# New order of one unit's work on all engines: half-row matmuls next to half-column ones, output projection two units later

### Which function is being tuned?

```
B, T, D = 4, 256, 256;  H, DK, M = 16, 128, 64
q, k = rope(x @ Wq.T), rope(x @ Wk.T);  v = x @ Wv.T;  g = x @ Wg.T
s   = clip(x @ Ws1.T @ Ws2.T + bs2, -32, 32)        # per head: T x M slots
es  = exp(s);  enz = exp(-cumlogsumexp(s, axis=T))
A   = tril(q @ k.T * DK**-0.5)
qv  = softmax(enz * (A @ es))
W2  = tril((qv * enz) @ es.T)
o   = W2 @ v
o_g = o * rsqrt(mean(o*o) + eps) * g_norm_weight * silu(g)
x   = layernorm(x + o_g @ Wo.T)
```

### Which lines change?

The order of each engine's list within a step changes, and the semaphores with it. On TensorE token_weights, carried_outputs and outputs move from the end of their own step into the next one, around slot_scores and carried_state; project_out moves from unit u - 1 to u - 2, directly behind scores; project_vg does tile 1 first; turn_scores goes ahead of project_k and turn_probs next to turn_outputs. ScalarE, VectorE and GpSimd get new orders that go with it; on GpSimd the root of the mean square (inverse_root) and the subtractions low_wo (b = 1) and low_q (b = 2) now stand between rotate_q and rotate_k. The state's PSUM tile moves to the bank of project_vg's tile 1. First step, last step and the tail follow. No operation is added or taken away.

```diff
@@ -157,7 +157,7 @@
         ps_q, ps_k, ps_s = ps[:, 0, :], ps[:, 1, :], ps[:, 0, :]
         ps_vg = ps[:, 2:4, :]
         ps_aw = ps[:, 4:6, 0:384]
-        ps_state = ps[:, 4, 384:512]
+        ps_state = ps[:, 3, 0:DK]
         ps_p, ps_ok, ps_qet = ps[:, 6, 0:256], ps[:, 6, 256:512], ps[:, 6, 0:256]
         ps_ogt = ps[:, 7, :]
...
+        def tiles_done(n, tt):
+
+            return TT * n + (tt + 1 if n == 0 else TT - tt)
...
                     after(pe, ve_sc, n)
+                    if n > 1:
+                        pe.wait_ge(ve_cum, n)
                     if b == 0:
                         pe.wait_ge(w_q, p + 1)
...
-                    after(pe, ac_val, TT * (n - 1) + tt + 1)
-                    after(pe, ac_th, TT * (n - 1) + tt + 1)
-                    after(pe, ve_gate, TT * (n - 1) + tt + 1)
+                    if n > 0:
+                        pe.wait_ge(ac_val, tiles_done(n - 1, tt))
+                        pe.wait_ge(ac_th, tiles_done(n - 1, tt))
+                        pe.wait_ge(ve_gate, tiles_done(n - 1, tt))
+                    if tt == 1:
+                        after(pe, ac_state, n)
                     if tt == 0:
                         after(pe, ve_og, n - 1)
                         after(pe, ac_sq, n - 1)
...
                 def scores(u):
-                    after(pe, ve_wt, 2 * u)
+                    after(pe, ve_wt, 2 * (u - 1))
...
@@ -373,7 +382,9 @@
 
                     b = u % B
                     after(pe, ac_state, u)
-                    pe.wait_ge(ac_val, TT * u + 1)
+                    pe.wait_ge(ac_val, TT * (u + 1))
+                    pe.wait_ge(ac_th, tiles_done(u, 1))
+                    pe.wait_ge(ve_gate, tiles_done(u, 1))
...
                     b = u % B
                     pe.wait_ge(ve_qet, u + 1)
                     pe.wait_ge(ac_state, u + 1)
+                    if u < LAST:
+                        pe.wait_ge(ve_at, 2 * (u + 1) + 2)
...
@@ -404,9 +417,9 @@
                 def carried_outputs(u):
 
                     if u < LAST:
-                        pe.wait_ge(ac_val, TT * (u + 1) + 1)
-                        pe.wait_ge(ac_th, TT * (u + 1) + 1)
-                        pe.wait_ge(ve_gate, TT * (u + 1) + 1)
+                        pe.wait_ge(ac_val, tiles_done(u + 1, 0))
+                        pe.wait_ge(ac_th, tiles_done(u + 1, 0))
+                        pe.wait_ge(ve_gate, tiles_done(u + 1, 0))
                         after(pe, ac_ogh, u)
                         after(pe, ve_ogl, u)
...
+                        else:
+                            pe.wait_ge(ve_qet, u + 2)
...
@@ -554,26 +570,27 @@
 
                 def step(u):
                     scores(u)
+                    if u > 1:
+                        project_out(u - 2)
                     project_q(u + 1)
+                    token_weights(u - 1)
+                    carried_outputs(u - 1)
                     if u == 1:
                         pe.wait_ge(s1_full, 1)
                     slot_scores(u)
                     carried_state(u)
+                    outputs(u - 1)
+                    turn_scores(u)
                     project_k(u + 1)
-                    turn_scores(u)
                     if u == 1:
                         pe.wait_ge(s1_ok, 6)
                     slots(u + 1)
+                    project_vg(u + 1, 1)
+                    turn_probs(u)
                     turn_outputs(u - 1)
                     project_vg(u + 1, 0)
-                    turn_probs(u)
-                    project_vg(u + 1, 1)
                     if u == LAST - 1:
                         turn_x1(0)
-                    token_weights(u)
-                    carried_outputs(u)
-                    project_out(u - 1)
-                    outputs(u)
 
...
                 def last_step():
                     scores(LAST)
+                    project_out(LAST - 2)
                     memory_scores(0, 0)
+                    token_weights(LAST - 1)
+                    carried_outputs(LAST - 1)
                     slot_scores(LAST)
                     carried_state(LAST)
-                    turn_outputs(LAST - 1)
+                    outputs(LAST - 1)
                     turn_scores(LAST)
                     memory_scores(0, 1)
                     turn_probs(LAST)
-                    project_out(LAST - 1)
+                    turn_memory(0, [0])
+                    turn_outputs(LAST - 1)
                     token_weights(LAST)
                     carried_outputs(LAST)
-                    turn_memory(0, [0])
+                    project_out(LAST - 1)
                     outputs(LAST)
...
@@ -616,8 +634,8 @@
                     step(u)
                 last_step()
                 turn_memory(0, [1])
+                turn_x1(1)
                 readout(0)
-                turn_x1(1)
...
                 def step(u):
                     p, b = divmod(u, B)
-                    square(u - 1)
                     off_diagonal(u)
-                    gate_tanh(u, 1)
                     if b == 1:
                         if u == 1:
                             act.wait_ge(gn_ok, 1)
                         split_wo(p)
                     swap_q(u + 1)
-                    values(u, 1)
                     copy_state(u)
                     if b == 2 and p + 1 < PAIRS:
                         split_q(p + 1)
+                    square(u - 1)
                     exp_scores(u)
+                    swap_k(u + 1)
+                    exp_slots(u + 1)
                     if b == 2 and p + 1 < PAIRS:
                         split_ws2(p + 1)
                     outputs_turned(u - 1)
-                    gate_tanh(u + 1, 0)
-                    values(u + 1, 0)
-                    swap_k(u + 1)
-                    exp_slots(u + 1)
+                    gate_tanh(u + 1, 1)
+                    values(u + 1, 1)
                     square_sums(u)
                     if u in W2_UNITS:
                         split_w2(W2_UNITS.index(u))
+                    gate_tanh(u + 1, 0)
+                    values(u + 1, 0)
                     if b == 2 and p + 1 < PAIRS:
+                        split_k(p + 1)
                         split_vg(p + 1)
-                        split_k(p + 1)
...
@@ -1215,50 +1238,47 @@
                 def step(u):
                     p, b = divmod(u, B)
                     causal_scores(u)
-                    mean_square(u - 1)
+                    gates(u, 1)
+                    gates(u, 0)
+                    if u > 1:
+                        accumulate(u - 2)
                     if u == LAST - 1:
                         moments_x1(0)
                     times_cos(u + 1, ps_q, qcos, pe_q, po_qr, ve_qcos)
+                    causal_weights(u - 1)
                     scaled_scores(u)
-                    gated(u - 1)
                     max_scores(u)
+                    if u == LAST - 1:
+                        norm_x1(0)
+                    mean_square(u - 1)
                     times_cos(u + 1, ps_k, kcos, pe_k, po_kr, ve_kcos)
                     clip(u + 1)
-                    gates(u, 1)
+                    gated(u - 1)
+                    cumulate(u + 1)
+                    slot_weights(u)
                     if 4 <= u < 4 + B:
                         mask_row(u - 4)
                     if u == 8:
                         any_valid()
-                    if u == LAST - 1:
-                        norm_x1(0)
-                    slot_weights(u)
-                    low_outputs(u - 1)
-                    gates(u + 1, 0)
                     if b == 2 and p + 1 < PAIRS:
                         low_ws2(p + 1)
-                    causal_weights(u)
+                    low_outputs(u - 1)
                     if u == LAST - 1:
                         x1_turned(0)
-                    cumulate(u + 1)
                     inverse_sums(u + 1)
...
@@ -1414,26 +1438,27 @@
                     p, b = divmod(u, B)
                     if b == 3 and p + 1 < PAIRS:
                         low_vg(p + 1)
-                    inverse_root(u - 1)
                     if u == LAST - 1:
                         root(0, var1, root1, t_var1, t_root1)
+                    q_times_sin(u + 1)
+                    rotate_q(u + 1)
+                    inverse_root(u - 1)
                     if b == 1:
                         low_wo(p)
-                    q_times_sin(u + 1)
                     if b == 2 and p + 1 < PAIRS:
                         low_q(p + 1)
-                    rotate_q(u + 1)
                     rotate_k(u + 1)
+                    if u in W2_UNITS:
+                        low_w2(W2_UNITS.index(u))
                     if b == 2 and p + 1 < PAIRS:
                         low_k(p + 1)
-                    if u in W2_UNITS:
-                        low_w2(W2_UNITS.index(u))
                     if u == LAST - 1:
                         low_w1(0)
 
                 def last_step():
```

(95 more changed lines are left out.)

### Where does the old version spend its time?

One profiled execution on the slowest core, in us unless ns is written; L12 is line 12 of the kernel. 1 busy time (PEld: TensorE's weight loads), 2 busy tenths in 40 slices (PEclk: granted clock), 3 DMA queues, 4 the chain that ended last, 5 costly groups with the idle time before them and its releaser, 6 DMA issues.

```text
span 511.3 us, 11430 instructions
## 1 busy us (share of the span) xinstructions
PE 500.5 (98%) x3754; PEld 438.6 (86%) x3754; DVE 413.8 (81%) x880; ACT 327.2 (64%) x974; POOL 279.5 (55%) x282
## 2 busy tenths in 40 slices
PE   8899999999999999999999999999999999999995
PEld 7788888888888888888888888888888867889895
DVE  5778888888888888888888888888888988777575
ACT  5676767666767676767676767676767562725633
POOL 2676756675767575756585758565856561022020
PEclk9999999999999999999999999999999999999999
DMA  8491200020002000200020002000000000000001
GB/s 287 182 426 74 89 2 22 1 88 2 22 2 90 1 22 0 89 1 22 2 88 2 22 2 89 1 21 2 2 1 3 1 0 2 2 0 22 22 1 41
DMA packets 6169, 22.36 MB, mean 44 GB/s; under 512 B 608, under 2 KB 2144, under 8 KB 4576
## 3 DMA queue, kind: packets, MB, share of 16 engines
q1 hardware_dynamic: 5840, 21.38, 11.6%
q10 hardware_dynamic: 272, 0.26, 0.2%
HBM read 20.59 MB, written 1.05 MB: 42 GB/s over the span
## 4 chain that ended last, share of the span: by engine, by line
PE 91%; issue 3%; POOL 2%; DVE 2%; DMA 1%; SPq 1%; ACT 1%; POOLq 0%; ACTq 0%; DVEq 0%
PE ps L291 54%; PE ps L356 5%; PE ps L367 3%; PE ps L426 3%; PE ps L434 3%; PE ps L425 3%; PE ps L357 3%; PE ps L401 3%; PE ps L492 2%; PE ps L515 2%; PE ps L416 1%; PE ps L402 1%; PE ps L391 1%; PE ps L385 1%; PE ps L369 1%
## 5 line engine op out<-in xcount | busy, mean ns | idle before, releaser
L656 ACT ACTIVATE rot<-ps 64x256 f32<-64x256 f32 x190 | 85.1, 448 | 42.5 <-DVE rot L945 39.8
L291 PE MATMUL ps<-xh,wh 128*128 128x256 f32 x256 | 78.0, 305 | 0.7 <-DVE wl L1032 0.7
L1364 POOL TENSOR_TENSOR rot<-rot,con 128x256 f32<-128x256 f32 x64 | 47.5, 742 | 51.0 <-ACT rot L656 51.0
L291 PE MATMUL ps<-xh,wl 128*128 128x256 f32 x256 | 72.5, 283 | 0.0
L291 PE MATMUL ps<-xl,wh 128*128 128x256 f32 x256 | 72.3, 282 | 0.0
L1373 POOL TENSOR_TENSOR rstd<-ss,con 128x4 f32<-128x4 f32 x32 | 32.6, 1018 | 61.4 <-DVE ss L1006 61.3
L975 DVE RECIPROCAL enzT<-cum 128x256 f32<-128x256 f32 x32 | 56.1, 1753 | 1.1
L291 PE MATMUL ps<-wh,xh 128*128 128x512 f32 x128 | 55.7, 435 | 0.3 <-POOL wl L1396 0.3
L291 PEld LDWEIGHTS ps<-xh,wh 128*128 128x128 f32 x256 | 48.9, 191 | 6.2 <-issue 5.3
L1368 POOL TENSOR_TENSOR rot<-rot 128x256 f32<-128x256 f32 x64 | 47.3, 739 | 8.5
L685 ACT ACTIVATE ee<-ps,nmx 128x64 f32<-128x64 f32 x128 | 38.4, 312 | 20.8 <-DVE nmx L987 20.7
(11 more groups left out here) (153 smaller groups left out, 1500.2 us busy)
## 6 DMA issues: line engine op xcount, KB each, us to landing
wraw<-w_pairs SPq DMA_DIRECT2D x7, 1088.0 KB, 5.0
woraw<-wo_pairs SPq DMA_DIRECT2D x8, 256.0 KB, 2.7
ctxf<-ctx_feat SPq DMA_DIRECT2D x1, 2048.0 KB, 7.7
ctxt<-ctx_tok SPq DMA_DIRECT2D x1, 2048.0 KB, 12.3
acc<-x_tok SPq DMA_DIRECT2D x1, 1024.0 KB, 8.4
w1raw<-w SPq DMA_DIRECT2D x1, 1024.0 KB, 14.2
w2s<-w SPq DMA_DIRECT2D x1, 1024.0 KB, 16.6
wraw<-w_pairs SPq DMA_DIRECT2D x3, 256.0 KB, 4.8
```

What stands on the lines that cost most here:

```text
L291: mm = pe.matmul(o, a, b, start=first and n == 0, stop=last and n == len(ops) - 1)
L656: return act.activation(o, i, ACT.Copy)
L1364: po.tensor_tensor(ksin[:, c], swk[:, c], sin, ALU.mult).then_inc(po_ksin, 1)
```

### What were the times without the change?

| | before |
|---|---|
| time, median of 3 runs | 512.89 us (512.58 to 513.39) |
| profiled execution | 513.07 us, span 511.3 us |
| TensorE busy | 500.5 us (98%) |
| VectorE, ScalarE, GpSimd busy | 413.8, 327.2, 279.5 us |
| TensorE in the chain that ended last | 91% |
| all waits of TensorE that the trace names | under 6 us, none over 1.2 us |
| granted clock | 0.998 |

### Faster or slower?

Slower: a run takes 5.2% more time than it did.

| | before | after |
|---|---|---|
| time, median | 512.82 us | 539.27 us (539.10 to 539.97, 4 runs) |
| ratio, 95% interval | | 1.0515 (1.0502 to 1.0528) |
| span of the profiled execution | 511.3 us | 537.6 us |
| TensorE busy | 500.5 us (98%) | 504.8 us (94%) |
| first scores of unit 1 to those of unit 31 | 28.84 to 414.21: 385.4 us | 26.32 to 435.75: 409.4 us |

A forecast was written before the change was run, and what follows sets the result against it. TensorE was taken as the loop's bound at 12.86 us a unit; steps of 13.1 and 14.0 us, 13.6 on average, 0.7 above before, gave 21 us over 30 steps, taken as 17: 530 us, range 507 to 539.

The forecast's parts named there:

- TensorE's own work falls: Loop on TensorE: fewer type changes save about 0.3 us, one tile shape change less about 0.1, leaving some 12.4 us.
- From outputs to turn_outputs: Within a unit: 3.5 us of matmuls beside a chain of about 4.2 us through gated, so TensorE waits 0.7 us.
- Weight subtractions ahead of rotate_k: GpSimd, two units of four: a 1.28 us subtraction between power and rotate_k makes scores another 0.9 us late.
- The first wait hides the second: From project_k to second head's scores: 5.0 us chain against about 4.5 us lead, hidden by the 0.7 us wait before turn_outputs.
- the allowance at the end: Total over 30 steps: 21 us taken as 17, because GpSimd's spans are rough and the tail may win a little.

### Why was the prediction right in its main mechanism and too low in its time?

**The main cause.** The slowdown is waiting of TensorE in the loop on two chains through the other engines, beside which the new order leaves too few matmuls. One ends in gated, for which turn_outputs waits, the other in the rotation of k, for which scores wait. With both cut (inverse root and half of k's rotation left out) and the small weight subtractions moved out of the way, the same TensorE order took 511.04 us, 0.31% less than the 512.87 us before; with them it takes 539.27. From the first scores of unit 1 to those of unit 31 the two differ by 26.7 us. The forecast was 530 us, range 507 to 539.

**TensorE's own work falls: right, smaller than said.** The prediction took 0.4 us off a step for three changes from float32 to float32r less and one change of tile shape less. With no waits the step measured 12.55 us against 12.80: 0.25 us. The price of one change of type, 0.08 to 0.10 us, held. The 0.1 for the tile shape was not seen: outputs now stand behind half-column matmuls, and their first two start 0.32 us apart where it was 0.22 behind project_out. In the changed kernel the first half-row matmul of token_weights starts 0.20 us behind the last of project_q, whose matmuls otherwise start 0.12 us apart. The Trainium skill, page "TensorEngine Tiling (Array Packing)", section "Key Properties", says that changing the tiling mode drains TensorE. The 0.08 us are in keeping with that; no run takes the change of shape by itself.

**From outputs to turn_outputs: right in size, but another path ended last.** Predicted were a chain of 4.2 us (squares, mean_square, root, gated) beside 3.5 us of matmuls and a wait of 0.7. In the changed kernel turn_outputs starts 4.24 us after outputs are through (210.61 to 214.85), in nearly every step of the loop. In the kernels without this wait it starts after 3.60, so the wait is 0.64. Steps with this wait alone are 13.24 us, predicted 13.1. The root did stand 0.25 us behind rotate_q, but it was through 0.17 us before gated started. Gated came right behind the cosine product of k and clip on VectorE, and that product waits for project_k. The two paths end so close together that the predicted 4.2 came out, which is in part luck. Which of them is worth what, no run separates: in the run without the root gated was also moved ahead of the cosine product.

**Weight subtractions ahead of rotate_k: right.** Predicted were scores 0.9 us later in half of the units and steps of 14.0 us. Measured: steps of 13.90, 0.66 us above the others. With the two subtractions, low_wo and low_q, moved away, those steps fell to 13.24 to 13.54 and the time to 531.69 us.

**"The first wait hides the second": right, and stronger than the waits' list lets one think.** With the wait at turn_outputs removed alone (root left out, gated moved forward) the time stayed at 539.12 us, because the wait at scores grew from 7.1 to 22.4 us in the list. Removing it with the subtractions out of the way gave nothing either (531.29 against 531.69). Moving gated forward made the second chain 0.08 us a step longer, which hides at most some 2.4 us. With the wait for k's rotation cut as well, the time fell to 515.58 us. Each chain alone holds the step, at 13.24 or 13.3 us; the longer one sets it, and their costs don't add. In most steps both hang on project_k: the rotation needs the cosine product of k, and gated stands behind it on VectorE.

**The step that failed: the allowance at the end.** The sum was 21 us for 30 steps, which is 534; the prediction then took 4 off because GpSimd's spans are rough and the tail might win. Nothing bore these 4 us out. GpSimd's durations were the same before and after (1.02 and 1.01 us for the root, 1.28 and 1.27 for a subtraction). And the end lost. The step of unit 30, which also turns x1 (0.5 us before, 0.4 after), grew by 1.9 us, from 13.64 to 15.52, where the other steps of the loop grew by 0.8 on average: norm_x1 (L1135) now stands ahead of mean_square (L1029) on VectorE, and turn_outputs waits 1.66 us by the list where the other steps have 0.47:

```profile
428.77 1.76 DVE L1135 TENSOR_SCALAR acc<-acc,mv,root 128x256 f32<-128x256 f32 x2
430.44 0.68 DVE L1029 TENSOR_REDUCE ss<-sq 128x4 f32<-128x516 f32 x1
```

```profile
433.44 0.66 PE L447 MATMUL ps<-con,og 128*128 128x128 f32 x4 [1.66 <-DVE og L1037]
```

From the scores of unit 31 to the first matmul of hidden (the feed-forward part) it took 28.6 us instead of 23.8. Part of that is work which now ends a step later: one project_out (1.5 us), one set of token weights and outputs (1.9); the first two steps of the kernel no longer have it. The rest is waits of 1.02 (outputs), 0.84 (turn_outputs) and 0.63 us (project_out), where before one of 0.41 stood. These make 5.5 us; from the outputs of unit 31 on, the new tail is 0.7 us shorter (12.5 against 13.2), all that it won.

**The sum as measured.** The 30 steps from unit 1 to unit 31 took 24.1 us more, the end 4.8 more, the start 2.5 less: 26.4 us, against 26.3 in the spans. The forecast's 21 us for the loop fits the steady steps: (13.24 + 13.90) / 2 is 13.57, predicted 13.6. Of the 9.4 us beyond the 17 that were forecast, 4 are the allowance, 3.1 the loop (1.2 of them in the step of unit 30), and 2.3 the end less the start, for which the sum had nothing.

### What carries over to other kernels?

When a new order brings two operations of one engine closer together, add up what runs beside them on the other engines, place in each list included, and compare it with the matmuls left in between; here 4.24 against 3.60 us made the wait. An operation can be held by its place behind another (gated behind clip) and not by its input. Where several chains close on the same step, price the step by the longest of them and not by the list of waits: the wait that is listed with 16 us was worth next to nothing while the other stood. Small weight jobs in an engine's list belong where that engine idles (GpSimd idled up to 5.9 us at the start of a step here), not ahead of an operation that ends a chain, and work shifted a step later must be followed to the end, where its waits are no longer covered.
